# Graph attention stage: one add in two halves, and three small VectorE instructions given to ScalarE

## What was changed

In attention only. The add of the edge features to the gathered rows is made in two instructions: the h4 half ahead of the product with h3, the h2 half after the scores. The normalised rows `x3` (one VectorE multiplication of 128x512) are made by ScalarE as eight scaled copies of 128x64. The copies of the gather indices (`index`) and of the band numbers (`numbers`) are made by ScalarE. The load of the next edge features now waits for the h2 half.

```diff
             def bands(self, dve, b, half=None, copied=False):
...
-                nc.vector.tensor_scalar(self.numbers[b.h][:], numbers_all[:, bass.ds(b.g, 1), :, :].rearrange("p g n k -> p (g n) k"),
-                                        1.0, None, ALU.mult).then_inc(self.s["numbers"], 1)
+                if not copied:
+                    nc.vector.tensor_scalar(self.numbers[b.h][:], numbers_all[:, bass.ds(b.g, 1), :, :].rearrange("p g n k -> p (g n) k"),
+                                            1.0, None, ALU.mult).then_inc(self.s["numbers"], 1)
...
                     def load_features(b):
                         if b.at(-2).exists:
-                            sp.wait_ge(s["hw"], b.g - 1)
+                            sp.wait_ge(s["h2_sum"], b.g - 1)
...
+                    def scaled(b):
+                        act.wait_ge(s["rstd"], b.g + 1)
+                        if b.at(-1).exists:
+                            act.wait_ge(s["kept"], b.g)
+                            act.wait_ge(s["x3_psum"], b.g)
+                        for t in range(WIDE):
+                            ins = nc.scalar.activation(x3[:, t, :], centred[:, t, :], ACT.Copy, scale=rstd[:, t:t + 1])
+                        ins.then_inc(s["x3"], 1)
+
+                    def numbers_copied(b):
+                        if b.at(-2).exists:
+                            act.wait_ge(s["S"], b.g - 1)
+                        nc.scalar.activation(sums.numbers[b.h][:], numbers_all[:, bass.ds(b.g, 1), :, :].rearrange("p g n k -> p (g n) k"), ACT.Copy
+                                             ).then_inc(s["numbers"], 1)
+
+                    def index_taken(b):
+                        if b.at(-2).exists:
+                            act.wait_ge(rows_loaded[b.h], b.round * 16 * K)
+                        nc.scalar.activation(sums.index[b.h][:], index_all[:, bass.ds(b.g, 1), 0, :].rearrange("p g k -> p (g k)"), ACT.Copy
+                                             ).then_inc(s["index"], 1)
+
                     def step(b):
                         l, ll = b.at(-1), b.at(-2)
+                        if b.k == 0 and b.fixed:
+                            index_taken(b)
+                            index_taken(b.at(1))
+                            numbers_copied(b)
+                        if b.at(1).exists:
+                            numbers_copied(b.at(1))
                         if ll.exists:
                             pairs_copied(ll)
                         if l.exists:
                             squared(l)
+                        if b.at(2).exists:
+                            index_taken(b.at(2))
                         if ll.exists:
                             pair_copied(ll, 0)
                             pair_copied(ll, 1)
...
                         if l.exists:
                             root(l)
+                            scaled(l)
...
                         h24 = h24_rows[b.h]
-                        nc.vector.tensor_tensor(h24[:], h24[:], w_rows[b.h][:], ALU.add).then_inc(s["hw"], 1)
-                        if b.at(2).exists:
-                            sums.take_index(b.at(2), 0)
-                        dve.wait_ge(s["hw"], b.g + 1)
+                        nc.vector.tensor_tensor(h24[:, :, D:2 * D], h24[:, :, D:2 * D], w_rows[b.h][:, :, D:2 * D], ALU.add).then_inc(s["h4_sum"], 1)
+                        dve.wait_ge(s["h4_sum"], b.g + 1)
                         dve.wait_ge(s["h3_rows"], b.g + 1)
...
                         nc.vector.tensor_tensor(below[:], score[:], top[:], ALU.subtract).then_inc(s["score"], 1)
+                        nc.vector.tensor_tensor(h24[:, :, 0:D], h24[:, :, 0:D], w_rows[b.h][:, :, 0:D], ALU.add).then_inc(s["h2_sum"], 1)
...
                         link(nc.vector.tensor_tensor(weight[:], exped[:], quotient[:], ALU.mult))
+                        dve.wait_ge(s["h2_sum"], b.g + 1)
                         nc.vector.tensor_tensor(msg[b.h][:], h24_rows[b.h][:, :, 0:D], weight[:].unsqueeze(2).to_broadcast([P, K, D]), ALU.mult).then_inc(s["msg"], 1)
...
                         if b.k == 0 and b.fixed:
-                            sums.take_index(b, 0)
-                            sums.take_index(n, 0)
                             own_split(b)
                             compare_across(b)
-                            sums.bands(dve, b)
+                            sums.bands(dve, b, copied=True)
...
                         if n.exists:
                             compare_across(n)
-                        if l.exists:
-                            dve.wait_ge(s["rstd"], l.g + 1)
-                            if l.at(-1).exists:
-                                dve.wait_ge(s["kept"], l.g)
-                                dve.wait_ge(s["x3_psum"], l.g)
-                            nc.vector.tensor_tensor(x3, centred[:], per_group(rstd[:]), ALU.mult).then_inc(s["x3"], 1)
                         if n.exists:
-                            sums.bands(dve, n)
+                            sums.bands(dve, n, copied=True)
```

More of the change, by code:

```diff
@@ L2231, in dve_third, with bands @@
                 nc.vector.tensor_tensor(self.third[b.h][:], self.rest[b.h][:], high(self.rest[b.h][:]), ALU.subtract).then_inc(self.s["split"], 1)
-            def bands(self, dve, b, half=None):
+            def bands(self, dve, b, half=None, copied=False):
                 tiles = (range(5), range(5, WINDOW_TILES), range(WINDOW_TILES))[2 if half is None else half]
@@ L3168, in attention @@
                 s = c.enter_context(phase_semaphores(nc, "f2_", SUM_NAMES + (
-                    "w_loaded0", "w_loaded1", "hw", "product", "score", "exp", "msg", "centred", "square", "sum_sq", "log", "rstd", "x3", "kept",
+                    "w_loaded0", "w_loaded1", "h4_sum", "h2_sum", "product", "score", "exp", "msg", "centred", "square", "sum_sq", "log", "rstd", "x3", "kept",
                     "x3_psum", "x3_T", "z", "z_out", "z_stored0", "z_stored1",
```

## The program it belongs to

```python
h1, h2, h3, h4 = (node_proj(x, Wk, bk, node_type) for k in 1..4)
w5e = einsum('mf,mfh->mh', edge_feat, W5[edge_type]) + b5[edge_type]
num = sum(h3[edge_dst] * (h4[edge_src] + w5e), axis=-1)
score = softmax((num / sqrt(16))[:, None], axis=-1)[:, 0]
msg = score[:, None] * (h2[edge_src] + w5e)
out = h1 + segment_sum(msg, edge_dst, num_segments=n)
x = layernorm(x + out)
```

## The kernel as it stood

| | |
|---|---|
| median of 3 runs | 3977.98 us |
| profiled execution, its time / its span | 3967.88 us / 3966.0 us |
| VectorE busy, 2800 to 3300 us (inside attention) | 96.6% |
| GpSimd busy, same stretch; gathers issued | 76.4%; 346 |
| TensorE busy, same stretch; granted clock per 100 us | 70.9%; 0.88 to 0.90 |
| ScalarE busy, same stretch | 33.6% |

### Its profile

How to read it: one execution, slowest core, us unless ns; L and a number is a source line. 1 busy time by engine, 2 the same in 40 slices (tenths; PEclk the granted TensorE clock), 3 DMA queues, 4 the chain that set the end, 5 groups by cost and what they waited for, 6 DMA issues and landing times. The chain is left out here.

```text
span 3966.0 us, 87871 instructions
## 1 busy us (share of the span) xinstructions
PE 2555.5 (64%) x27690; PEld 2023.1 (51%) x27690; DVE 2833.5 (71%) x6644; ACT 1254.0 (32%) x2848; POOL 2815.7 (71%) x2374
## 2 busy tenths in 40 slices
PE   0767767767677674998967777775776777233332
PEld 0555555555555553666645555554555555233332
DVE  3565665565656655656658888886999998588887
ACT  0222222222222221555534444442333333111111
POOL 2577777777777774777767777765777775677774
PEclk9777777777777776999987888887888888565655
DMA  8465555555655554666644444445676775355554
GB/s 332 115 133 123 124 124 121 126 122 122 133 122 123 124 119 82 154 162 166 164 109 101 114 115 110 115 104 143 188 192 189 195 192 162 91 121 122 122 122 96
DMA packets 1038855, 544.86 MB, mean 137 GB/s; under 512 B 727890, under 2 KB 954781, under 8 KB 1037158
## 3 DMA queue, kind: packets, MB, share of 16 engines
q1 hardware_dynamic: 924264, 435.15, 41.1%
q0 software_dynamic: 109888, 82.28, 14.1%
q10 hardware_dynamic: 4638, 26.62, 1.6%
HBM read 323.99 MB, written 219.83 MB: 137 GB/s over the span
## 5 line engine op out<-in xcount | busy, mean ns | idle before, releaser
L2475 POOL DMA_INDIRECT sent_sum<-x_all,m_scat_idx x392 | 667.0, 1701 | 241.6 <-issue 133.3
L3248 POOL DMA_INDIRECT f_h_rows<-h_t,f_index x441 | 490.8, 1113 | 188.4 <-issue 123.0
L2986 POOL DMA_INDIRECT f_rows<-y_t,f_index x441 | 470.0, 1066 | 138.6 <-issue 126.8
L2463 POOL DMA_INDIRECT x_all<-in_x,m_idx x392 | 419.2, 1069 | 156.5 <-issue 111.0
L3540 POOL DMA_INDIRECT f_sent<-z_t,f_senders x392 | 410.4, 1047 | 167.2 <-issue 111.2
L538 PE MATMUL bank<-f_third,f_S 128*128 128x64 bf16 x3381 | 438.6, 217 | 0.0
L538 PE MATMUL bank<-f_rest,f_S 128*128 128x64 bf16 x3381 | 438.4, 218 | 0.0
L538 PE MATMUL bank<-f_rows,f_S 128*128 128x64 bf16 x1127 | 179.6, 238 | 386.6 <-DVE f_third L2231 386.6
L2776 DVE TENSOR_TENSOR x_all<-bank,m_r_parts 128x512 f32<-128x512 f32 x147 | 82.1, 558 | 436.1 <-ACT m_r_parts L2637 436.1
L538 PEld LDWEIGHTS bank<-f_third,f_S 128*128 128x128 bf16 x3381 | 374.4, 114 | 0.0
L538 PEld LDWEIGHTS bank<-f_rest,f_S 128*128 128x128 bf16 x3381 | 373.1, 114 | 0.6
(11 more groups left out here) (300 smaller groups left out, 8161.3 us busy)
## 6 DMA issues: line engine op xcount, KB each, us to landing
f_w_rows<-w_t SPq DMA_DIRECT2D x49, 576.0 KB
sent_sum<-x_all ACTq DMA_DIRECT2D x12, 2096.0 KB, 29.7
m_src_row<-in_src_lin SPq DMA_DIRECT2D x49, 512.0 KB
w_t<-x_all SPq DMA_DIRECT2D x49, 512.0 KB
f_own<-own_t SPq DMA_DIRECT2D x98, 256.0 KB
h_t<-f_h_out SPq DMA_DIRECT2D x98, 256.0 KB
z_t<-f_z_out SPq DMA_DIRECT2D x98, 256.0 KB
x_all<-in_x_T SPq DMA_DIRECT2D x49, 288.0 KB
```

Source lines behind the costliest of these rows:

```text
L2463: pool.indirect_dma_start(sent_x[b.h][:, t, :], None, io["x"], bass.IndirectOffsetOnAxis(ap=idx[b.h][:, t:t + 1], axis=0)).then_inc(gather ...
L2475: pool.indirect_dma_start(sent_sum[k], bass.IndirectOffsetOnAxis(ap=scat_idx[e.h][:, t:t + 1], axis=0), rows_b[e.h][:, t, :], None, comput ...
L2986: pool.indirect_dma_start(in_rows[b.h][:, k, :], None, y1_t, bass.IndirectOffsetOnAxis(ap=sums.index[b.h][:, k:k + 1], axis=0)).then_inc(r ...
L3248: pool.indirect_dma_start(h24_rows[b.h][:, k, :], None, h24_t, bass.IndirectOffsetOnAxis(ap=sums.index[b.h][:, k:k + 1], axis=0)).then_inc ...
```

## Timing with the edit

The edit hardly moved the run time (-0.47%).

| | before | after |
|---|---|---|
| median of 7 runs each | 3974.12 us (3967.22 to 3980.01) | 3957.26 us (3948.23 to 3961.82) |
| ratio, 95% interval | | 0.9953 (0.9937 to 0.9969), 18.7 us less |
| profiled execution, its time / its span | 3967.88 / 3966.0 us | 3961.82 / 3959.9 us |
| VectorE busy, 2800 to 3300 us | 96.6% | 93.2% |
| ScalarE busy, same stretch | 33.6% | 51.7% |

The 18.7 us are 0.47% of the median before; the two medians differ by 16.9 us.

What follows compares the result with a forecast made beforehand. VectorE was taken to set attention's pace, with GpSimd's gathers and TensorE close behind. Three quarters of 49 groups at -0.5 us and a quarter at +0.5 us gave some 12 us less: 3966 us, range 3937 to 3994 us.

Steps and rivals of the forecast that it cites:

- the limit that it gave to GpSimd: Attention: GpSimd's gathers and issue take 12.5 us a group, so at most about 26 us can be taken out.
- the wait for TensorE: Attention, ahead of the product with h3: VectorE arrives 1.6 us sooner and waits, making such a group about 0.5 us slower.
- 0.5 us for three groups of four: Attention: three quarters of the 49 groups, taken as held by GpSimd, become 0.5 us shorter each.
- VectorE's saving: Attention: VectorE alone would gain 0.86 us a group, 42 us in all.
- its two terms: Attention, VectorE per group: 1.04 us lost with normalised rows, numbers and index; 0.18 us come back with the second add.
- That quarter: Attention: a quarter of the 49 groups wait for TensorE at 1.2 GHz and become 0.5 us slower each.
- The split of the add: Attention, VectorE: the 1.34 us add becomes two of 0.76 us, costing 0.18 us a group.
- The strongest way to the other side: Attention: the product waits for TensorE in all 49 groups, each 0.5 us slower, about 4002 us; slower was given 0.21.

## Looking back

### Why the prediction was right

The prediction was 3966 us, 12 us less than before, in a range from 3937 to 3994. Measured were 3957 us, by the ratio 18.7 us less. The outcome was right, and two of its three steps were not: the limit that it gave to GpSimd was not there, and the wait for TensorE was mis-sized. That a group became 0.49 us shorter, where the prediction had 0.5 us for three groups of four, is luck: it took the 0.5 us from GpSimd's limit, and they came from VectorE's saving less a new wait for TensorE.

**The main cause.** VectorE sets the pace of the 49 attention groups, and the change took three instructions from it: the normalised rows, the indices and the band numbers. With these three with ScalarE and the add whole, the kernel was at 0.9943 of the time before (0.9922 to 0.9965), as fast as the whole change at 0.9953; with the split add alone it was at 1.0001 (0.9986 to 1.0015). So the gain is that of the three instructions. Attention as a whole became 18.9 us shorter in the mean of two executions each, the timed runs 18.7 us.

**VectorE's saving was right as a sum, its two terms were not.** Forecast were 0.86 us a group: 1.04 us less by three instructions, 0.18 us more by the second add. From busy share and group time, VectorE's work went from 0.966 x 13.19 = 12.74 us to 0.932 x 12.70 = 11.84 us, 0.90 us less. The same product is 0.948 x 12.52 = 11.87 us with the three instructions alone, 0.87 us less, and 0.972 x 13.03 = 12.67 us with the split alone, about as before (a second execution of the kernel before gives 12.65). So the three instructions were worth less than their rows add up to, the second add cost none of its 0.18 us, and the two errors cancelled. The Trainium skill (Perfetto Trace Analysis, section "Optimizing Scalar/DVE Operations") says that work may pay to be moved to ScalarE where VectorE is saturated; this case agrees, with VectorE at 96.6% and ScalarE at 33.6% before.

**The wrong step: GpSimd as the limit.** The prediction took 12.5 us of gathers and issue a group for a floor that holds three quarters of the groups. With eight gathers instead of nine (the rows of the ninth tile left as they were) the changed kernel kept its time (0.9951 against 0.9953), and GpSimd's wait for the messages grew from 25.5 to 76.5 us. GpSimd was close and not the limit. Its own time was no constant: the gathers took 1113 and 1082 ns in two executions of the kernel before, and 1060 ns in both of the changed one. Its gathers and their issue came to fill the group when TensorE was given less work as well: at 12.21 us a group it waited 0.3 us for the messages in the whole stage. The 0.5 us was the way from this floor to a group of 13.0 us, worked out from 346 gathers in 500 us; 342 start in that stretch, and a group takes 13.19 us.

**The mis-sized step: TensorE.** The prediction read one group, in which TensorE's one-hot products were over 6.6 us after the third part and just ahead of VectorE's product, and put a quarter of the groups there, at 0.5 us slower each. That quarter was a share of time: with the granted clock at 0.88 to 0.90, TensorE is at 1.2 GHz for about a quarter of it. The trace of the kernel before has that level in part of TensorE's run in 31 of 42 groups. The group that was read is of a rare kind among them, 6 of 42. In the other 25 TensorE was through at 5.4 to 5.9 us while VectorE came to the product at 6.7: there was slack of about a microsecond to use up before any wait. VectorE now comes there at about 5.16 us where it need not wait, so the product waits in 30 of 42 groups, 0.54 us in the mean, and those groups are still shorter than before. Three products in a row of the changed kernel start at 3002.97, 3015.12 and 3027.98 us: 12.15 and, with a wait, 12.86 us, against 13.19 before. With a sixth of TensorE's products ahead of the product left out, the wait fell to 0.05 us, a group to 12.21 us, and the kernel to 0.9899: this wait is where the other half of VectorE's 0.90 us went, its idle time a group having grown from 0.45 to 0.86 us.

**Why TensorE has two speeds.** In a waiting group of the changed kernel its 64-column products start 53 ns apart in the middle of the run, where the granted clock is 0.50 (1.2 GHz), and 30 ns apart at its end, where it is 1.00 (2.4 GHz); in a group without a wait it is 1.00 throughout, and they start 28 ns apart. The Trainium skill (TensorE: Matmul & The Clock Gate, section "Wait — 56ns, not 53.3ns?") gives the time from one product's start to the next as N columns at 1.2 GHz, or N columns at 2.4 GHz plus about 2.5 ns; worked out for 64 columns this is an estimate of 53 and 29 ns, and the trace agrees with its 53 and 28 to 30 ns.

**The split of the add.** It was expected to cost, and the timed runs show neither cost nor gain. By its rows it adds 0.15 us (744 and 751 ns for 1343), of which VectorE's busy time a group shows nothing. It lengthens the way behind the product, but in the changed kernel the h2 half runs while VectorE would otherwise wait for ScalarE's exponentials: with the add whole and the three instructions with ScalarE, that wait was 11.3 us in 43 groups, with the add in halves none. The Trainium skill (Perfetto Trace Analysis, section "Optimizing Scalar/DVE Operations") says that breaking up instructions may let work be completed sooner where ScalarE or VectorE is unsaturated and makes others idle; VectorE, 96.6% busy, was nearly saturated here, and the split alone left the time as it was (1.0001).

**The strongest way to the other side**, a product that waits for TensorE in every group and makes each 0.5 us slower, had the wait right in most groups and its effect wrong: it takes back part of a gain, and a group that waits takes 12.92 us from product to product in the mean and at most 13.04, against 13.19 for a mean group before.

**Left open.** The profiled executions of the changed kernel were only 6 and 8 us shorter than those of the kernel before, since the convolution ahead of attention was longer in them; it differs by up to 9 us between executions of one kernel. It was longer in all six executions with a changed attention (644.3 to 654.0 us) than in the two of the kernel before (638.4 and 643.1), so whether any of that belongs to the change was not settled; the timed gain, as large as attention's own, shows no sign of it.

### To carry to other kernels

When work leaves the engine that sets the pace, look for the next wait in the whole distribution of groups, and not in one group of the timeline: here the group that was read had 0.3 us of slack and most had a microsecond. A share of time at a lower clock says nothing of the share of groups that it touches: here a quarter of the time lay in three groups of four. A second engine whose sum comes near the group's time is a limit only if it never waits; a run that takes work from it settles that, as the eight gathers did. The next gain is named by the run that removes the new wait: TensorE's h3 products between third part and product were worth 21 us.

### What was not expected of the hardware

- The gathers on GpSimd, untouched by the change, were shorter wherever VectorE's add was in halves. With nine gathers a group their mean was 1113, 1082 and 1084 ns in the three executions with the whole add (the kernel before twice, and the one with only the three instructions moved), and 1060, 1060, 1049 and 1054 ns in the four with the halves. So in these runs it goes with the split and not with the three instructions; what makes it so was not isolated.
- Eight scaled copies of 128x64 take ScalarE 2.02 us in a row, where one VectorE instruction of 128x512 took 0.68 us; ScalarE's busy share rose from 33.6% to 51.7%, and this cost nothing that the runs show.
